# A broadcast load of 128 partitions is cut to 97 in the two attention rounds of a graph network kernel

## The chip, the cores and the metric

One Trainium2 chip, one of its cores. The metric is the device time of one execution in microseconds (us); lower is better. The kernel before takes 8051.86 us, the median of 3 runs (8051.12 to 8052.15).

## The reference

A graph of 3125 nodes with 64 features and 103125 edges, sorted by destination, goes through seven rounds of message passing: one normalised sum, two attention layers, one relational sum and three edge-wise networks with a maximum over each node's edges. The change touches only the attention layers, which the reference computes (twice) as

```python
q = x @ wq + bq; k = x @ wk + bk; v = x @ wv + bv
e = edge_attr @ we
ke = k[src] + e
score = jnp.sum(q[dst] * ke, axis=-1) / jnp.sqrt(jnp.asarray(ke.shape[-1], x.dtype))
smax = jax.ops.segment_max(score, dst, num_segments=n_nodes)
a = jnp.exp(score - smax[dst])
denom = jax.ops.segment_sum(a, dst, num_segments=n_nodes)
alpha = a / denom[dst]
msg = alpha[:, None] * (v[src] + e)
out = jax.ops.segment_sum(msg, dst, num_segments=n_nodes)
out = out + x @ ws + bs
```

## The kernel before, in words

The edges are cut into chunks of EC = 512 (four tiles of 128); there are C = 202 chunks. Every round streams over the chunks. The rows of a chunk hold KA = 97 numbers an edge: 64 features, 32 edge attributes and a one. A segmented sum over an edge's destination runs along the free axis with one VectorE scan (L1341) on 97 partitions, in which the multiplier `decay` is 0 where a new destination starts and 1 elsewhere. Inside a tile `decay` comes from `flags`, one byte an edge, stored in DRAM at the start of the program.

Each engine has a program of its own, and semaphores tie them. A helper (`chunks`) writes each engine's steps with a lag for each stage. In an attention round:

- SyncE (SP) issues the loads of each chunk in `fetch_att`: the one-hot table into `sel` (L816), four windows of the query table into `win_sb` (L822), the edge attributes (L824), and every fourth chunk the penalties `pens_sb` (L814). It runs four chunks ahead of the consumer: `sel` and the windows of chunk c wait for `query_ready` of chunk c-4, and `pens_sb` waits for `ref_ready` of the group of four chunks two groups back.
- Every fourth chunk, SP also issues `fetch_near` (L804), right behind chunk 4g's loads and ahead of the next chunk's: the flags of four chunks (4 x 512 bytes), read from DRAM and broadcast over the partitions of `sel[:, 0:4, ...]`. It goes into one of two halves of `sel`, and has its own semaphore.
- GpSimd (POOL) gathers source rows, TensorE (PE) turns the windows into queries (L1148), DVE makes scores and per group of four chunks a running maximum (L1387 to L1426), ACT makes weights (L1012, L1022) and `decay`.
- ACT reads the flags back in `decays` (L1032), nine chunks behind its newest chunk, through `near_att`, which is `sel[0:KA, ...]`, so 97 partitions. ACT also issues the store of the finished sums (L1049) on its own DMA queue.

SP's instructions run in order, and so do the DMAs of its queue on each DMA engine.

Of the kernel before, what the change touches and what calls it, by code (L numbers as in the profile page):

```python
# [26 lines left out]
P = 128  # L27
TC = 4
EC = TC * P
# [21 lines left out]
KA = D + DE + 1  # L51
# [6 lines left out]
def gnn_kernel(nc, src, typ, wgt, dst_row, dst_prev, dst_tile, first, edge_t, x, W, out):  # L58
    f32, i32, bf16, f8 = mybir.dt.float32, mybir.dt.int32, mybir.dt.bfloat16, mybir.dt.float8e4
    u8 = mybir.dt.uint8  # L60
# [6 lines left out]
    def dram(name, shape, dt):  # L67
        return nc.dram_tensor(name, shape, dt).ap()
# [8 lines left out]
    flags = dram("flags", (C, EC), u8)  # L77
# [3 lines left out]
    with ctx:  # L81
        def sb(name, shape, dt=f32):
            return ctx.enter_context(nc.sbuf_tensor(name, shape, dt))
# [75 lines left out]
        sel = sb("sel", [P, U, 3 * EC], f8)  # L159
# [167 lines left out]
        def wait(eng, *pairs):  # L327

            found = []
            for s, value in pairs:
                if isinstance(value, int) and value <= 0:
                    continue
                if isinstance(s, Signal):
                    s, value = s.sem, value + s.before
                found.append((s, value if isinstance(value, int) else eng.to_reg(value)))
            if not all(isinstance(value, int) for _, value in found):
                eng.wait_ge(pool_pre, PRE_POOL)  # L340
            for s, value in found:
                eng.wait_ge(s, value)
# [361 lines left out]
        def _(sp):  # L704
# [64 lines left out]
            for q in rounds:  # L769
# [28 lines left out]
                def fetch_near(c, s, n):  # L798
                    if s % GC:
                        return  # L800
                    gs_, m = s // GC, min(GC, C - c) if isinstance(c, int) else GC
                    of = slice(c, c + m) if isinstance(c, int) else bass.ds(c, m)
                    wait(sp, (q.decay_ready, 2 * (c - GC)))
                    sp.dma_start(sel[:, 0:m, (1 + gs_) * EC:(2 + gs_) * EC].bitcast(u8),  # L804
                                 flags[of, :].rearrange("(o u) e -> o u e", o=1).to_broadcast([P, m, EC]))\
                        .then_inc(q.near_ready[gs_].sem, 16)

                def fetch_att(c, s, n):
# [49 lines left out]
                if k == SUM:  # L858
                    chunks(sp, q.steps, (0, fetch_batch), (0, fetch_edges), (3, store_edges), (U + 2, store_onehots),
                           ring=2 * U)  # L860
                elif k == REL:
                    chunks(sp, q.steps, (0, fetch_batch), ring=2 * U)
                elif k == ATT:
                    chunks(sp, q.steps, (0, fetch_att), (GC, fetch_near), ring=UA)
                else:
                    chunks(sp, q.steps, (0, fetch_pair))
# [634 lines left out]
```

## Time and profile before

| | |
|---|---|
| median of 3 runs | 8051.86 us |
| the profiled execution | 8052.15 us |
| its span | 8050.2 us |
| TensorE's mean granted clock | 0.837 |
| PE, DVE, ACT, POOL busy | 4278.3, 2503.7, 2071.7, 5546.3 us |
| first and last L804 load | 1181.2 and 3479.4 us |
| DMA packets, bytes | 2187581, 925.65 MB |

Of the span, the two attention rounds are the part from about 1160 to 3490 us. There the granted clock is 1.00 and the DMA engines are busy for about 0.7 of the time on the mean. The span and the execution's own time differ by 2 us, which lies around the span and is no part of the trace.

### The profile page before, as it was taken

Reading aid. Unit: us, or ns where it says so; the run is one execution under the profiler, and the core shown is the slowest. Engines: PE = TensorE matmul, PEld = TensorE weight load, DVE = VectorE, ACT = ScalarE, POOL = GpSimd, SP = SyncE. Lnnn points to the kernel's source line nnn. Section 1 sums busy time; section 2 is a strip of 40 time slices with the busy share of each in tenths; the row PEclk is TensorE's granted clock in tenths of the full one; section 3 lists DMA queues with packets and bytes.
Section 4 is the critical chain, followed back from the end, with each engine's and each line's share of the span. In section 5 each row is a group of like instructions: output and inputs, shape, how many; then the busy total and the mean of one; then the engine's idle time right before and its main releaser. Section 6 shows DMA issues by size and latency. Waiting matters only on the chain.

```text
span 8050.2 us, 123362 instructions
## 1 busy us (share of the span) xinstructions
PE 4278.3 (53%) x24036; PEld 2775.3 (34%) x24036; DVE 2503.7 (31%) x4334; ACT 2071.7 (26%) x6406; POOL 5546.3 (69%) x5874
## 2 busy tenths in 40 slices
PE   3444435555555555566333326666646666466664
PEld 2333324444444444442222213333323333233332
DVE  5444435555535555531333331111111111111112
ACT  1111114444424444431111111111111111111111
POOL 6777757666637666633777757777767777577776
PEclk9999999999999999999999996565555656556565
DMA  5566647777736767622222224444444544344443
GB/s 144 150 150 150 150 102 151 150 151 151 152 87 151 152 152 151 149 61 93 60 59 59 59 60 109 111 112 112 101 96 112 112 111 111 86 112 111 111 111 87
DMA packets 2187581, 925.65 MB, mean 115 GB/s; under 512 B 1607262, under 2 KB 2070694, under 8 KB 2181094
## 3 DMA queue, kind: packets, MB, share of 16 engines
q1 hardware_dynamic: 1078982, 458.38, 23.1%
q10 hardware_dynamic: 921120, 272.38, 14.6%
q0 software_dynamic: 187392, 193.93, 13.3%
q8 instruction: 30, 0.49, 0.0%
q14 instruction: 57, 0.47, 0.0%
HBM read 657.22 MB, written 266.58 MB: 115 GB/s over the span
## 4 chain that ended last, share of the span: by engine, by line
PE 45%; issue 36%; POOL 9%; DVE 4%; DMA 4%; ACT 2%; ACTq 0%; DVEq 0%; POOLq 0%
POOL edges_a L906 8%; PE ps L1213 8%; PE ps L1205 7%; PE ps L1136 6%; PE ps L1132 6%; PE ps L1148 5%; PE ps L1197 4%; PE ps L1122 3%; DMA edges_a<-src_table,idx 3%; PE ps L584 2%; PE ps L1113 1%; PE ps L635 1%; PE ps L577 1%; POOL edges_a L913 1%; PE ps L1181 1%
## 5 line engine op out<-in xcount | busy, mean ns | idle before, releaser
L906 POOL DMA_INDIRECT edges_a<-src_table,idx x4040 | 3821.5, 946 | 1519.6 <-issue 1165.5
L913 POOL DMA_INDIRECT edges_a<-src_table,idx x1616 | 1524.6, 943 | 768.5 <-issue 448.8
L1341 DVE TENSOR_TENSOR_SCAN st<-pen,st,ps 128x512 f32<-128x512 f32 x300 | 383.9, 1280 | 2591.9 <-PE ps L1205 2591.7
L1132 PE MATMUL ps<-ident,edges_a 128*128 128x128 f32 x1212 | 563.5, 465 | 1173.1 <-issue 1024.6
L1213 PE MATMUL ps<-ident,st 64*128 64x64 f32 (+2 forms) x4444 | 926.2, 361 | 430.3 <-issue 395.1
L1122 PE MATMUL ps<-ident,edges_a 128*64 128x128 f32 x1616 | 419.1, 415 | 1255.1 <-DVE edges_a L1359 672.7
L1213 PEld LDWEIGHTS ps<-ident,st 64*128 64x128 f32 (+2 forms) x4444 | 704.9, 215 | 1043.9 <-issue 997.0
L1341 DVE TENSOR_TENSOR_SCAN st<-edges_a,st,ps 64x512 f32<-64x512 fp8e4 x402 | 511.2, 1272 | 874.9 <-issue 475.8
L1132 PEld LDWEIGHTS ps<-ident,edges_a 128*128 128x128 f32 x1212 | 219.3, 181 | 1428.8 <-issue 1266.4
L1040 ACT ACTIVATE edges_a<-ps,b 128x512 f32<-128x512 f32 x303 | 208.2, 687 | 1912.6 <-PE ps L1136 1912.6
L1122 PEld LDWEIGHTS ps<-ident,edges_a 128*64 128x64 f32 x1616 | 216.4, 158 | 1337.7 <-issue 1256.5
L1136 PE MATMUL ps<-sel,win_sb 128*64 128x128 fp8e4 x7272 | 647.7, 313 | 0.0
L1205 PE MATMUL ps<-edges_a,w 128*128 128x512 f32 x606 | 625.5, 1136 | 0.0
L1374 DVE TENSOR_TENSOR prod<-ps,edges_a 128x388 f32<-128x388 f32 x404 | 227.0, 562 | 977.7 <-PE ps L1148 906.8
L976 ACT ACTIVATE hb<-ps 128x256 f32<-128x256 f32 (+1 forms) x808 | 349.9, 433 | 697.3 <-PE ps L1213 671.1
L1341 DVE TENSOR_TENSOR_SCAN st<-decay,st,ps 97x512 f32<-97x512 f32 x402 | 511.7, 1273 | 8.9 <-PE ps L1197 8.7
L1022 ACT ACTIVATE weighted<-edges_a,weight 128x97 f32<-128x97 f32 x1616 | 473.2, 364 | 83.4 <-ACT hb L976 75.8
L1197 PE MATMUL ps<-ident,weighted 128*97 128x128 f32 x1616 | 461.5, 439 | 56.8 <-issue 48.8
L1148 PE MATMUL ps<-win_sb,sel 128*128 128x97 bf16 x4848 | 474.6, 283 | 31.4 <-DMA win_sb<-dst_table 31.4
L1136 PEld LDWEIGHTS ps<-sel,win_sb 128*64 128x64 bf16 x7272 | 357.4, 152 | 267.5 <-issue 263.3
L1148 PEld LDWEIGHTS ps<-win_sb,sel 128*128 128x128 fp8e4 x4848 | 425.8, 143 | 53.0 <-DMA win_sb<-dst_table 33.1
L1197 PEld LDWEIGHTS ps<-ident,weighted 128*97 128x97 f32 x1616 | 341.8, 278 | 85.1 <-issue 66.0
(189 smaller groups left out, 3531.6 us busy)
## 6 DMA issues: line engine op xcount, KB each, us to landing
states_sum<-hb ACTq DMA_DIRECT2D x1010, 128.0 KB
win_sb<-dst_table SPq DMA_DIRECT2D x1616, 72.8 KB
edges_a<-src_table,idx POOLq DMA_INDIRECT x5656
states_att<-hb ACTq DMA_DIRECT2D x404, 194.0 KB
win_sb<-dst_table ACTq DMA_DIRECT2D x1212, 48.0 KB
win_sb<-dst_table SPq DMA_DIRECT2D x1212, 48.0 KB
dst_b<-in_dst_row SPq DMA_DIRECT2D x50, 1024.0 KB, 5.7
sel<-onehots SPq DMA_DIRECT2D x303, 128.0 KB
```

What stands on the lines that cost most here:

```text
L906: pool.indirect_dma_start(rows[:, s, j * D:(j + 1) * D], None, srcs[q.r], bass.IndirectOffsetOnAxis(ap=idx[:, s, j:j + 1], axis=0))\
L913: pool.indirect_dma_start(xe_a[:, s, j * KA:j * KA + D], None, srcs[q.r], bass.IndirectOffsetOnAxis(ap=idx_a[:, s, j:j + 1], axis=0))\
L976: nc.scalar.activation(hb[:, v, 0:TC * kw], bank(BACK, s)[:, 0:TC * kw], ACT.Copy)\
L1022: last = nc.scalar.activation(weighted[:, s % V, j * KA:(j + 1) * KA], xe_a[:, s, j * KA:(j + 1) * KA], ACT.Copy, scale=weight[:, gs_, o + ...
L1122: last = nc.tensor.matmul(bank(TURNED, s)[0:D, j * P:(j + 1) * P], rows[:, s, j * D:(j + 1) * D], ident[:, :], is_transpose=True, start=Tr ...
L1132: nc.tensor.matmul(bank(TURNED, s)[:, at_j], rows[:, s, j * P:(j + 1) * P], ident[:, :], is_transpose=True, start=True, stop=False)
L1136: last = nc.tensor.matmul(bank(TURNED, s)[h * D:h * D + D, at_j], win_pair(s, j, h)[:, i * D:(i + 1) * D], sel[:, s, h * EC + j * P:h * EC ...
L1148: last = nc.tensor.matmul(bank(TURNED, s)[:, j * KA:(j + 1) * KA], sel[:, v, j * P:(j + 1) * P], win_att(v, j)[:, i * KA:(i + 1) * KA], st ...
L1197: last = nc.tensor.matmul(bank(QUERY, s)[0:KA, j * P:(j + 1) * P], weighted[:, s % V, j * KA:(j + 1) * KA], ident[:, :], is_transpose=True ...
L1205: nc.tensor.matmul(bank(QUERY, s), w2[:, q.r - 4, :], xe[:, s, :], start=True, stop=True).then_inc(q.lifted.sem, 1)
L1213: last = nc.tensor.matmul(bank(BACK, s)[:, j * w:(j + 1) * w], st[0:w, s % V, j * P:(j + 1) * P], ident[0:w, 0:w], is_transpose=True, star ...
L1341: nc.vector.tensor_tensor_scan(st[0:w, s % V, :], d0, d1, init, op0, op1).then_inc(q.st_ready.sem, 1)
```

## The change

The broadcast of the flags in `fetch_near` writes 97 partitions instead of 128. Nothing else is changed. The consumer reads partitions 0 to 96 in both kernels. The instructions of all engines stand in the same order and number; only the shape of this one DMA differs, 97x4x512 for 128x4x512 (and x2x512 for the last group of a round).

```diff
                     wait(sp, (q.decay_ready, 2 * (c - GC)))
-                    sp.dma_start(sel[:, 0:m, (1 + gs_) * EC:(2 + gs_) * EC].bitcast(u8),
-                                 flags[of, :].rearrange("(o u) e -> o u e", o=1).to_broadcast([P, m, EC]))\
+                    sp.dma_start(sel[0:KA, 0:m, (1 + gs_) * EC:(2 + gs_) * EC].bitcast(u8),
+                                 flags[of, :].rearrange("(o u) e -> o u e", o=1).to_broadcast([KA, m, EC]))\
                         .then_inc(q.near_ready[gs_].sem, 16)
```

This is the place on SP, from the last two loads of a group's first chunk (a window of the query table, the edge attributes) over the flags load to the next chunk's one-hot table and the read of its window starts:

```order
 L822 DMA win_sb<-dst_table 128x291
 L824 DMA edges_a<-edge_rows 128x4x32
-L804 DMA sel<-flags 128x4x512
+L804 DMA sel<-flags 97x4x512
 L816 DMA sel<-onehots 128x512
 L818 TENSOR_LOAD first_i
```

Nothing moved: the load keeps its place, with another shape.

## Rows read from the trace of the kernel before

**Rows 1.** The page's list of DMA issues: loads of the flags.

```profile
sel<-flags SPq DMA_DIRECT2D x100, 256.0 KB
sel<-flags SPq DMA_DIRECT2D x2, 128.0 KB
```

**Rows 2.** Stretches of the attention rounds; columns as its second line says.

```profile
core 0: us, PE busy (x) PEld busy (x) DVE busy (x) ACT busy (x) POOL busy (x), PEclk, DMA share, GB/s
1788.00:1810.00 22.00, 12.85 (x88) 10.64 (x88) 11.32 (x22) 10.43 (x38) 15.03 (x16) 1.00 0.72 150
```

**Rows 3.** Timeline of one group: start us, us, engine, line, what, count.

```profile
1777.28 1.19 PE L1148 MATMUL ps<-win_sb,sel 128*128 128x97 bf16 x12
1783.05 0.34 DVE L1423 SCALAR_TENSOR_TENSOR ref<-pens_sb,ps,seg_max 16x128 f32<-16x128 f32 x1 [0.25 <-PE ps L1178]
...
1785.58 1.16 PE L1148 MATMUL ps<-win_sb,sel 128*128 128x97 bf16 x12
...
1799.17 1.19 PE L1148 MATMUL ps<-win_sb,sel 128*128 128x97 bf16 x12
...
1807.66 1.16 PE L1148 MATMUL ps<-win_sb,sel 128*128 128x97 bf16 x12
...
1809.16 0.61 ACT L1032 ACTIVATE decay<-sel 97x508 f32<-97x508 fp8e4 x1
```

**Rows 4.** Timeline of SP's DMA issues in the same group.

```profile
1783.64 0.33 SPq L814 DMA_DIRECT2D pens_sb<-pens  x1
...
1788.33 0.38 SPq L804 DMA_DIRECT2D sel<-flags  x1
1789.03 0.35 SPq L816 DMA_DIRECT2D sel<-onehots  x1
1789.97 1.90 SPq L822 DMA_DIRECT2D win_sb<-dst_table  x4
...
1799.99 0.38 SPq L824 DMA_DIRECT2D edges_a<-edge_rows  x1
1805.58 0.33 SPq L814 DMA_DIRECT2D pens_sb<-pens  x1
...
1810.13 0.40 SPq L804 DMA_DIRECT2D sel<-flags  x1
```

**Rows 5.** The DMA queues in 1770 to 1792 us: packets, MB, share of 16 engines.

```profile
DMA packets 8066, 3.26 MB, mean 148 GB/s; under 512 B 4834, under 2 KB 7811, under 8 KB 8066
...
q1 hardware_dynamic: 5448, 1.94, 40.9%
q10 hardware_dynamic: 2112, 0.79, 14.2%
q0 software_dynamic: 506, 0.52, 13.9%
```

**Rows 6.** The DMA queue in 8044.5 to 8047 us: a store of 128 partitions.

```profile
q1 hardware_dynamic: 528, 0.13, 23.3%
...
out_x<-xn SPq DMA_DIRECT2D x1, 128.0 KB
```

**Rows 7.** The DMA queue in 8048.5 to 8050.2 us: the last store, 53 partitions.

```profile
q1 hardware_dynamic: 54, 0.01, 3.5%
```

**Rows 8.** Stretches in that last store; columns as rows 2.

```profile
8048.60:8048.80 0.20, 0.00 (x0) 0.00 (x0) 0.00 (x0) 0.00 (x0) 0.00 (x0) 0.50 0.03 6
...
8049.00:8049.20 0.20, 0.00 (x0) 0.00 (x0) 0.00 (x0) 0.00 (x0) 0.00 (x0) 0.50 0.08 18
```

**Rows 9.** Timeline of SP: the issue of that last store.

```profile
8047.97 0.30 SPq L500 DMA_DIRECT2D out_x<-xn  x1
```

**Rows 10.** A stretch of the start, mostly 512-byte rows; columns as rows 2.

```profile
6.00:7.00 1.00, 0.00 (x0) 0.00 (x0) 0.86 (x1) 0.00 (x0) 1.00 (x1) 1.00 1.14 323
```

**Rows 11.** Timeline of SP's DMA issues at the start.

```profile
4.05 0.63 SPq L706 DMA_DIRECT2D wgt_sb<-in_wgt  x1
4.72 1.11 SPq L706 DMA_DIRECT2D xn<-in_x  x1
5.88 6.76 SPq L706 DMA_DIRECT2D wq<-in_q_w  x1
12.68 0.43 SPq L706 DMA_DIRECT2D wq<-in_q_b  x1
```

**Rows 12.** The DMA queue in 12 to 13 us.

```profile
q1 hardware_dynamic: 825, 0.21, 92.2%
```

**Rows 13.** Who waited for the window loads of L822: us, times.

```profile
  PE ps L1148: 31.4, 8
```

**Rows 14.** Issues of ACT's stores of the sums (timeline).

```profile
1790.54 0.42 ACTq L1049 DMA_DIRECT2D states_att<-hb  x1
```

**Rows 15.** The page's list of DMA queues: SP's.

```profile
q1 hardware_dynamic: 1078982, 458.38, 23.1%
```

## The prediction

> **What bounds the kernel now.** I read the page's list of DMA issues first, for how often the changed load runs: 100 times with four chunks (256 KB) and twice with two [rows 1]. So whatever it costs or saves is paid about 100 times, once in a group of four chunks of the two attention rounds.
>
> Next comes the timeline of one group, for its period and what sets it. From one flags load to the next 21.80 us pass (1788.33 to 1810.13) [rows 4], and the group's first query comes 21.89 us after that of the group before (1777.28, 1799.17) [rows 3]. The reader is to see where PE waits: after the first query at 1777.28 the next starts only at 1785.58, since maxima, references and weights of the group before are worked out between. None of this is a wait for the flags. The window loads are hardly waited for either: PE lost 31.4 us to them in 8 waits in the whole program [rows 13].
>
> Then SP's own queue, since the changed DMA is issued there. SP issues without a pause from the penalties at 1783.64 to the edge attributes at 1799.99 + 0.38, and then idles until 1805.58 [rows 4]. It is held there by `ref_ready` (the reference of the group before is made at 1783.05, and 1783.64 follows) [rows 3, 4]. That is 5.21 us of spare time in 21.80, and 16.59 us of work. The loads have slack at their consumers: `sel` and windows issued right behind the flags (1789.03 to 1791.87) are used by the query at 1807.66, and the flags issued at 1788.33 are first read at 1809.16, 20.8 us later [rows 3, 4].
>
> Last the DMA engines. In a group they carry 8066 packets and 3.26 MB, and are busy 40.9 + 14.2 + 13.9 = 69% of the time, on the mean of all 16 [rows 5]. The stretch of one group says the same, 0.72, with TensorE at a granted clock of 1.00 [rows 2].
>
> **The change, part by part.** What it removes: 31 of 128 partitions, 31 x 4 = 124 packets of 512 bytes a group. At the queue's mean of 0.409 x 16 x 22 us / 5448 = 26.4 ns a packet [rows 5] that is 3.3 us of one engine, 0.2 us if spread over 16, of engines that are 30% idle and that nobody waits for. By itself it is worth nothing, and at most 0.2 us x 100 = 20 us.
>
> What it adds is in how the load is spread. The trace has one DMA with a partition count that shares no factor with 16: the program's last store, 53 rows. It shows 54 packets, 53 rows and one for the semaphore, where the store of 128 partitions (512 rows of 256 bytes) shows 528, that is 512 and 16 [rows 6, 7]. Its packets took 3.5% of 16 engines for 1.7 us, 0.95 us of engine time in all, 17.6 ns each, and in its full stretches the share is 0.08 and 18 GB/s [rows 7, 8]; 23.3% x 16 x 2.5 us / 528 = 17.7 ns is the same packet on 16 engines [rows 6]. So the 53 rows went through one engine, one after another. 97 is prime as 53 is, and I expect its 388 packets and one for the semaphore to go through one engine too. The Trainium skill says so as a rule ("DMA: Bandwidth & Descriptors", section "Why a DMA increments its semaphore by 16 and not by 1"): a copy runs on the largest number of engines up to 16 that divides the slowest dimension of both sides, 127 partitions run on one. By that rule this load has one engine; by a plain count of bytes it would be a quarter cheaper. The 53-row store agrees with the rule.
>
> How long that one engine needs. 512-byte rows at the start flow at 323 GB/s, 20.2 GB/s an engine, 25.4 ns a row [rows 10]; with 26.4 ns from above, 389 packets take 9.9 to 10.3 us. The same engine has to serve its share of the other two queues, which is 14.2 + 13.9 = 28% of the time [rows 5]; if all of that lies beside it, 10.3 / 0.72 = 14.3 us, if none, 9.9. I take 12, half way, since part of the share is packets that wait themselves. From issue to the first packet the last store took about 0.7 us (8047.97 to the stretch from 8048.60) [rows 8, 9], and older loads stand ahead, so I take 1 us. The flags then land near 1788.33 + 13 = 1801.3, at the latest about 1804. They are read at 1809.16, so their own wait stays hidden.
>
> What is queued behind them is not so surely hidden. At the start SP issues the load of `xn`, 24 x 128 rows of 256 bytes, 192 for an engine. The next DMA, a small one of 64 rows, took 6.76 us to issue (5.88 to 12.64), where its neighbours take 0.43 to 1.11 [rows 11], and in the stretch from 12 to 13 us only 825 of the 3088 packets of `xn` and its follower are left [rows 12]. So SP stood still until the descriptors of the large load had nearly all been taken. With 389 on one engine, the `sel` load behind the flags (1789.03) should be held in the same way until about the flags' last packet, 1788.33 + 1 + 12 less about a microsecond that may remain in the queue: near 1801. SP has then lost about 11.5 us out of its row, and its spare 5.21 us take up less than half. The sum for a group: 16.59 us of SP work and 11.5 us held, 28.1 us against 21.80, +6.3. The ends are 16.6 + 9.2 = 25.8 (+4.0; 9.9 + 1 us, less 0.7 to the next issue and 1 left in the queue) and 16.6 + 13.6 = 30.2 (+8.4; 14.3 us and nothing left in the queue). SP is late next, and not compute: PE, DVE and ACT have 12.85, 11.32 and 10.43 us in 22 [rows 2], and their chain of 21.8 us runs beside the hold, on chunks already loaded.
>
> Over 100 groups, less the first ones of a round where SP is ahead anyway: +6.2 x 100 = +620 us, from +400 to +840. The sum is made against the profiled execution, 8052.15 us, which is 0.3 us above the median of the runs: 8672, rounded to 8670.
>
> **Rivals.**
>
> A, the delay stays in the one engine. For: after the start no issue on SP took nearly as long. Against: rows 11. Then SP goes on, and only this engine's share of later loads is late. `sel` and windows for 1807.66 would land near 1804, in time. What can still decide is that engine's load a group: 0.69 x 22 = 15.2 us less 33 packets and plus 389, 356 x 26.4 ns = 9.4 us, gives 24.6 us against 21.80, +280 us in 100 groups. By bytes alone it is (3.26 MB / 16 + 183 KB) / 20.2 GB/s = 19.1 us, which hides. So 8052 to 8330; I take 8200.
>
> B, ACT is held too. ACT issues the store of its sums at 1790.54 [rows 14], between the loads. If its issue waits behind the same descriptors, ACT stands still until about 1801, 10.8 us, and with it decay, weights and everything in the group's chain; the period becomes 21.8 + 10.8 = 32.6 us, +1080, 9130 us. For: two engines may share what makes descriptors. Against: no row shows an ACT issue that was held. The same page of the Trainium skill says (section "Queues, rings and completion order") that SP and ACT have no descriptor generator of their own; nothing in this trace tests it.
>
> C, the change is no cost, and a small gain if anything. This is the case on the other side: the load spreads over all 16 engines as before, or the engines' 30% idle time and the 18.6 us between issue and use swallow it. It decides if the flags are done within about 6 us, the spare time of SP; then the time is 8052 less 0 to 20 us. For: three slacks in the group. Against: rows 7 and 8.
>
> **How the numbers follow.** SP held: 0.50, 8670 us (8450 to 8890). A: 0.28, of which 0.05 end within 0.2%. B: 0.12. C: 0.10, of which 0.02 are faster by more than 0.2%. 0.2%, 16 us, is about what a measurement of this kernel can tell from no change. So faster 0.02, same 0.13, slower 0.85. The range of 8 in 10 leaves out C, the hidden part of A and the far half of B: 8090 to 9100.
>
> **What would show it.** One engine: in the page the packets of queue q1 fall from 1078982 [rows 15] by 124 x 100 + 62 x 2 = 12524 rows and 15 x 102 = 1530 semaphore packets, 14054 in all; if the load still used 16 engines, only the 12524 would go. SP held: a `sel` issue (L816) behind each flags load of 8 us or more, flags loads 26 to 30 us apart, no idle time before the penalties, and PE waiting for window loads. A: L816 at 0.35 us as before, the period under 25 us. B: L1049 issues of up to 10 us on ACT. C: the period of 21.8 us unchanged. I am wrong if the flags' one engine is not seen, or if SP's issue is not where the time is lost.

## The result

The kernel with the 97-partition load takes 8439.59 us (median of 4 runs, 8436.26 to 8450.4) against 8051.49 us before (median of 4): a ratio of 1.0484, with a 95% interval of 1.0467 to 1.0503. It moves 31 partitions less for each flags load and is 388 us slower.

The page of the kernel after:

```profile
span 8432.2 us, 123362 instructions
...
PEclk9999985555555555555555555566655556565655
...
q1 hardware_dynamic: 1064928, 451.96, 21.9%
...
PE 30%; issue 29%; SPq 21%; POOL 9%; DMA 7%; DVE 3%; ACT 1%; ACTq 0%; POOLq 0%; DVEq 0%
SPq L816 10%; POOL edges_a L906 8%; PE ps L1205 6%; PE ps L1136 6%; SPq L822 6%; PE ps L1132 5%; PE ps L1213 4%; DMA edges_a<-src_table,idx 3%; PE ps L1122 3%; DMA sel<-flags 2%; PE ps L584 2%; SPq L824 2%; SPq L818 2%; PE ps L1113 1%; DMA win_sb<-dst_table 1%
```

The reader is to see two things. SP's queue fell from 1078982 packets [rows 15] to 1064928, by 14054: 12524 rows of 512 bytes and 1530 packets for the semaphores, 15 for each of the 102 loads. So each flags load has one semaphore packet, and one engine carries it. And SP's DMA issues (`SPq`) make up 21% of the chain that ended last. L816 alone, the issue that stands right behind the flags load, has 10%. The chain of the kernel before has no issue of SP in it:

```profile
PE 45%; issue 36%; POOL 9%; DVE 4%; DMA 4%; ACT 2%; ACTq 0%; DVEq 0%; POOLq 0%
```

SP's DMA issues in the same stretch as [rows 4] (start us, us, engine, line, what, count), kernel after:

```profile
1791.30 0.34 SPq L814 DMA_DIRECT2D pens_sb<-pens  x1
...
1795.85 0.29 SPq L804 DMA_DIRECT2D sel<-flags  x1
1796.45 9.24 SPq L816 DMA_DIRECT2D sel<-onehots  x1
1806.47 1.88 SPq L822 DMA_DIRECT2D win_sb<-dst_table  x4
...
1816.34 0.38 SPq L824 DMA_DIRECT2D edges_a<-edge_rows  x1
1817.09 0.34 SPq L814 DMA_DIRECT2D pens_sb<-pens  x1
...
1821.35 0.29 SPq L804 DMA_DIRECT2D sel<-flags  x1
1821.87 9.16 SPq L816 DMA_DIRECT2D sel<-onehots  x1
```

The issue of `sel` takes 9.24 us instead of 0.35, the idle time ahead of the penalties (1799.99 + 0.38 to 1805.58 in [rows 4]) is gone, and from one flags load to the next 25.50 us pass instead of 21.80. Over the 100 intervals inside the two rounds the mean is 25.47 us against 21.55, worked out from the starts of L804 (the first ones of each round are shorter, since SP runs ahead there, and so is the last one). That is 3.92 x 100 = 392 us; the spans differ by 8432.2 - 8050.2 = 382 us, and the remaining 10 us lie where the rounds start and end.

PE now waits for the windows that are issued behind the held `sel`. The timeline of PE and then what its line waited for, kernel after:

```profile
1799.40 1.19 PE L1148 MATMUL ps<-win_sb,sel 128*128 128x97 bf16 x12
1811.70 1.14 PE L1148 MATMUL ps<-win_sb,sel 128*128 128x97 bf16 x12 [3.76 <-DMA win_sb<-dst_table]
...
  PE ps L1148: 406.9, 107
```

The gap between a group's first query and its second was 8.30 us in [rows 3] (1777.28 to 1785.58) and is 12.30 here. Waits of PE for the window loads rose from 31.4 us in 8 [rows 13] to 406.9 in 107. That is (406.9 - 31.4) / 100 = 3.8 us a group, the lost time by another view.

### The profile page after: what moved, and what is told of

It is laid out like the page before. It is cut to its first block, busy times and chain, and to the rows that moved or that the text cites. A ratio compares the mean times of both kernels' runs of the same rounds, so it can differ in the third digit from the quotient of the medians.

```text
span 8432.2 us, 123362 instructions
## 1 busy us (share of the span) xinstructions
PE 4261.9 (51%) x24036; PEld 2772.4 (33%) x24036; DVE 2506.4 (30%) x4334; ACT 2090.8 (25%) x6406; POOL 5548.3 (66%) x5874
## 3 DMA queue, kind: packets, MB, share of 16 engines
q1 hardware_dynamic: 1064928, 451.96, 21.9%
## 4 chain that ended last, share of the span: by engine, by line
PE 30%; issue 29%; SPq 21%; POOL 9%; DMA 7%; DVE 3%; ACT 1%; ACTq 0%; POOLq 0%; DVEq 0%
SPq L816 10%; POOL edges_a L906 8%; PE ps L1205 6%; PE ps L1136 6%; SPq L822 6%; PE ps L1132 5%; PE ps L1213 4%; DMA edges_a<-src_table,idx 3%; PE ps L1122 3%; DMA sel<-flags 2%; PE ps L584 2%; SPq L824 2%; SPq L818 2%; PE ps L1113 1%; DMA win_sb<-dst_table 1%
## 5 line engine op out<-in xcount | busy, mean ns | idle before, releaser
L1148 PE MATMUL ps<-win_sb,sel 128*128 128x97 bf16 x4848 | 472.1, 282 | 406.9 <-DMA win_sb<-dst_table 406.9
L1032 ACT ACTIVATE decay<-sel 97x508 f32<-97x508 fp8e4 x404 | 253.0, 626 | 651.0 <-DVE st L1341 601.2
```

The source lines that it names most:

```text
L1148: last = nc.tensor.matmul(bank(TURNED, s)[:, j * KA:(j + 1) * KA], sel[:, v, j * P:(j + 1) * P], win_att(v, j)[:, i * KA:(i + 1) * KA], st ...
```

## The experiments

Two theories had to be told apart. S: SP is held at the issue behind the flags load while one engine works off its 389 descriptors (one for each row of 512 bytes and one for the semaphore), and a group lasts the longer of the old 21.8 us and SP's row, 16.6 us of work and the hold. E: the hold is by the way, and what costs is one engine's load or the late landing of what stands behind it. A third, N, is plainer: a load on fewer than 128 partitions is slow.

Each run was timed and profiled, and each differs from the kernel after in what its diff shows. Lines of a diff that are left out are marked with `...`. The ratios are to the kernel before.

**112 partitions.**

```diff
-    sel[0:KA, 0:m, ...] <- flags ... .to_broadcast([KA, m, EC])
+    sel[0:112, 0:m, ...] <- flags ... .to_broadcast([112, m, EC])
```

> The flags load writes 112 partitions instead of 97: 16 x 7, so all 16 engines, 28 rows and a semaphore packet each. Theory S (SP's row: a group of four chunks lasts the longer of 21.8 us and 16.6 us of SP work plus the time for which the issue behind the flags load is held, and the hold comes from 389 descriptors in one engine's ring): no hold, L816 at 0.35 us everywhere, period 21.8 us, 8050 us, same as before. Rival N (any partition count below 128 is slow, for instance since the load is no longer a full tile): 8440 us.

8052.72 us, a ratio of 0.9999 (0.9989 to 1.0009). L816 is back at a median of 0.33 us behind the flags loads. N is out: it is not the smaller tile. The page's row of SP's queue:

```profile
q1 hardware_dynamic: 1072518, 455.07, 23.0%
```

The packets are 1072518, 6464 fewer than before, and 16 x 404 = 6464 rows: all 16 semaphore packets are there again.

**122 partitions.** As above with 122, which is 2 x 61.

> 122 partitions, 2 x 61: two engines, 244 rows and a semaphore packet each. In the changed kernel some 290 of 389 packets had gone, at about 28.5 ns each, when SP went on, so about 95 remain in the ring at release. Theory S: hold (245 - 95) x 28.5 ns = 4.3 us, below SP's spare time of 5.2 us, so 8050 us although L816 shows holds of 4 to 5 us. If nothing may remain in the ring the hold would be 7 us and the period 23.6 us, 8230 us. Rival E (one engine's load and late landings set the period, SP's hold is by the way): that engine has 15.2 + 212 x 28.5 ns = 21.2 us a group, just hidden, and loads behind the flags land late: 8050 to 8150 us.

8057.4 us, ratio 1.0005 (0.9995 to 1.0015). SP's issues:

```profile
1812.61 0.34 SPq L816 DMA_DIRECT2D sel<-onehots  x1
...
1816.53 0.31 SPq L804 DMA_DIRECT2D sel<-flags  x1
1817.07 5.22 SPq L816 DMA_DIRECT2D sel<-onehots  x1
```

The hold is there, 5.19 us in the median, and costs nothing: SP has 5.21 us to spare, and the mean interval of the flags loads is 21.63 us. A hold below the spare time is hidden, as S wants it. The hold is somewhat longer than the 4.3 us expected.

**127 partitions.** As above with 127, a prime.

> 127 partitions, a prime like 97: one engine with 508 rows and a semaphore packet, 120 packets more than the changed kernel, and one partition fewer than the kernel before. Theory S: hold 9.1 + 120 x 28.5 ns = 12.5 us, period 16.6 + 12.5 = 29.1 us, 8050 + 7.2 x 100 = 8780 us. Rival N (the number of partitions matters, not its factors): near 8050 us. Rival E: engine load 15.2 + 476 x 28.5 ns = 28.8 us, so also near 8750 us.

8802.93 us, ratio 1.0931 (1.0912 to 1.0949). One partition fewer than the kernel before, and 751 us slower:

```profile
1797.12 0.29 SPq L804 DMA_DIRECT2D sel<-flags  x1
1797.64 12.61 SPq L816 DMA_DIRECT2D sel<-onehots  x1
...
1826.37 0.29 SPq L804 DMA_DIRECT2D sel<-flags  x1
1826.98 13.02 SPq L816 DMA_DIRECT2D sel<-onehots  x1
```

The mean interval is 29.13 us, the median hold 12.81. S: 16.59 + 12.81 - 0.35 = 29.05. N falls here once more. E fits this number too, so the next two were needed.

**The flags load ahead of the chunk's other loads.** 97 partitions.

```diff
-    chunks(sp, q.steps, (0, fetch_att), (GC, fetch_near), ring=UA)
+    chunks(sp, q.steps, (GC, fetch_near), (0, fetch_att), ring=UA)
```

> The changed kernel (97 partitions) with fetch_near ahead of fetch_att in SP's step, so the flags load is issued ahead of the penalties of the next group, where SP had its idle time before, and not behind that chunk's loads. Nothing is left out. Theory S: the held instruction is now L814 (penalties), for about 9 us; SP's row has the same sum, 16.6 + 9 = 25.6 us, and the time stays at 8440 us within 30. Rival E (what costs is that sel and windows right behind the flags land late): the flags are gone earlier against the compute's own waiting stretch and the period falls to 22 to 24 us, 8100 to 8300 us.

8460.28 us, ratio 1.0503 (1.0486 to 1.0521), so as slow as the kernel after. The held instruction is another one:

```profile
1797.26 0.29 SPq L804 DMA_DIRECT2D sel<-flags  x1
1797.90 9.75 SPq L814 DMA_DIRECT2D pens_sb<-pens  x1
1807.96 0.36 SPq L816 DMA_DIRECT2D sel<-onehots  x1
...
1823.46 0.29 SPq L804 DMA_DIRECT2D sel<-flags  x1
```

L814 takes 9.33 us in the median, `sel` 0.36, and the mean interval is 25.68 us. Whatever DMA is next in SP's row is held; the sum of the row is what counts, and the place of the load in the group is not. The run also rules out that ACT waits for flags that land late: here a group's flags are first read 26.4 us after their issue in the median, against 13.9 in the kernel after (from the starts of L804 and L1032), and the kernel is no faster.

**The edge attributes issued by ACT.** 97 partitions; SP has four issues less in a group, and the DMA engines carry the same bytes.

```diff
-                    wait(sp, (q.weighted, c - UA + 1))
-                    sp.dma_start(xe_a[...], edge_rows[...]).then_inc(q.edge_ready[s].sem, 16)
+                def edges_att(c, s, n):
+                    wait(act, (q.weighted, c - UA + 1))
+                    act.dma_start(xe_a[...], edge_rows[...]).then_inc(q.edge_ready[s].sem, 16)
...
-                    chunks(act, ..., (0, indices_att), ...)
+                    chunks(act, ..., (0, indices_att), (1, edges_att), ...)
```

Among the lines left out, ACT also waits once, ahead of the first of the two rounds, until the edge rows are stored in DRAM.

> The changed kernel (97 partitions), with the load of the edge attributes (L824) issued by ACT one step later in place of SP; nothing is left out, and the DMA engines carry the same. SP's row loses four issues of 0.38 us and their gaps, about 0.62 us each, 2.5 us a group. Theory S (SP's row of 16.6 us and the hold of 9.1 us is the period): 25.5 - 2.5 = 23.0 us, 8440 - 250 = 8190 us, and the hold stays near 9 us. Rival E (late landings or one engine's load set the period): 8440 us within 30, since the engine carries the same.

8288.98 us, ratio 1.0292 (1.0275 to 1.031): 151 us less than the kernel after, where E expected no gain. The mean interval is 23.97 us. But the gain is smaller than the 250 us expected, and the row shows why:

```profile
1805.48 0.29 SPq L804 DMA_DIRECT2D sel<-flags  x1
1806.09 10.36 SPq L816 DMA_DIRECT2D sel<-onehots  x1
1817.22 1.91 SPq L822 DMA_DIRECT2D win_sb<-dst_table  x4
```

The hold grew from 9.13 to 10.24 us in the median. The row without the hold shrank by 2.5 us as expected, and 1.1 us came back in the hold. That the edge rows, now on ACT's queue (`q10`), take turns with the flags on the same engine would explain it. The queues in 6 us of a hold in the kernel after, and in 4 us of a hold here:

```profile
q0 software_dynamic: 149, 0.15, 25.4%
q1 hardware_dynamic: 221, 0.11, 7.0%
...
q0 software_dynamic: 115, 0.11, 15.6%
q1 hardware_dynamic: 106, 0.05, 4.8%
q10 hardware_dynamic: 66, 0.02, 2.0%
```

SP's queue moved 37 packets a microsecond with ACT's queue silent, and 27 beside it. In the last 5 us of every hold between 1300 and 2200 us it is 169 packets against 144 in the mean, with none and 89 of ACT's queue beside them. This fits, but no run changes it alone.

**The flags load issued by ACT.** 97 partitions, `fetch_near` moved from SP's steps to ACT's, behind `decays` of the same step; ACT also waits once a round until the flags are stored in DRAM.

```diff
-    chunks(sp, q.steps, (0, fetch_att), (GC, fetch_near), ring=UA)
+    chunks(sp, q.steps, (0, fetch_att), ring=UA)
...
-    chunks(act, ..., (0, indices_att), (B + LW + 2, states_out), ...)
+    chunks(act, ..., (0, indices_att), (GC, fetch_near), (B + LW + 2, states_out), ...)
```

> The changed kernel with the 97-partition flags load issued from ACT's queue, behind its decays of the same step, instead of SP's; nothing is left out. Theory S with a hold that belongs to the issuer's own queue: SP's L816 is back at 0.35 us, the next DMA issue on ACT (L1049) is held for about 9 us less what ACT does between the two, and since ACT is in the chain of 21.8 us the period becomes 28 to 31 us, 8650 to 8950 us. Rival G (the two queues share what makes descriptors, and a full ring holds both): SP's L816 is held as well, 8800 us or more. Rival H (ACT has time to spare there): near 8050 us.

8960.17 us, ratio 1.1122 (1.1104 to 1.1141). The timeline of ACT's and SP's issues around one hold (line numbers of this kernel, in which `sel` is loaded at L806 and the windows at L812):

```profile
1812.77 0.28 ACTq L1039 DMA_DIRECT2D sel<-flags  x1
...
1813.40 9.01 ACTq L1049 DMA_DIRECT2D states_att<-hb  x1
1813.66 0.35 SPq L806 DMA_DIRECT2D sel<-onehots  x1
1814.63 1.88 SPq L812 DMA_DIRECT2D win_sb<-dst_table  x4
1822.60 0.21 ACT L991 ACTIVATE kept_row<-run_diff 1x16 f32<-1x16 f32 x1 [8.93 <-issue]
```

ACT's next DMA is held for 9.01 us, and in these 9 us SP issues five DMAs at their usual 0.35 and 0.47 us. SP's `sel` issues took 0.34 us in the median of the whole run and 1.06 at most. So the hold belongs to the queue that issued the load, and the queues do not hold one another. It also shows the price where the issuer has no spare time: 909 us instead of 388. The median hold of ACT is 9.32 us, and 21.80 + 9.32 - 0.40 = 30.7 us against a mean interval of 31.09: the hold is added whole to the group. The time lies 10 us above the range that was expected, 8650 to 8950.

**Two loads, 96 partitions and 1.**

```diff
+                    for a, b in ((0, 96), (96, KA)):
-                    sp.dma_start(sel[0:KA, ...], ... .to_broadcast([KA, m, EC])).then_inc(..., 16)
+                        sp.dma_start(sel[a:b, ...], ... .to_broadcast([b - a, m, EC])).then_inc(..., 16)
...
```

The semaphore of the flags now counts 32 for each pair of loads, and ACT waits for 32.

> The 97 partitions in two DMAs, 96 (six for each of 16 engines) and 1 (one engine, 4 rows). Nothing is left out. Theory S: no hold; SP's row grows by one issue of 0.5 us, inside its 5.2 us to spare; 8050 us, same as before within 8 us. Rival N (97 partitions are the cost, however cut): 8440 us.

8050.77 us, ratio 0.9996 (0.9986 to 1.0005). The same 97 partitions cost nothing when all but one go through 16 engines. Each of the two flags loads takes 0.58 us to issue in the median. My expectation had one engine for the single partition; the packets of SP's queue, 1066862, are 12120 fewer than before, that is 12524 rows less and 404 semaphore packets more, 4 for each load of four chunks and 2 for each of two: with one partition the load was spread by its chunks.

**111 partitions.** 3 x 37.

> 111 partitions, 3 x 37: three engines, 148 rows and a semaphore packet each. The holds so far, 5.19, 9.13 and 12.81 us at 245, 389 and 509 descriptors, lie on a line of 28.9 ns for each descriptor over about 70. Theory S: hold (149 - 70) x 28.9 ns = 2.3 us, period 21.8 us, 8053 us. If a number of engines that is no power of two were served in another way (one engine): 444 descriptors, hold 10.8 us, 8600 us.

8055.57 us, ratio 1.0002 (0.9993 to 1.0012). The hold is 3.13 us in the median, 0.8 more than expected, and hidden. The kernels that differ only in the number of partitions:

| partitions | engines | descriptors an engine | median issue behind the flags, us | mean interval, us | time, us |
|---|---|---|---|---|---|
| 128 (before) | 16 | 33 | 0.35 | 21.55 | 8051.49 |
| 112 | 16 | 29 | 0.33 | 21.54 | 8052.72 |
| 111 | 3 | 149 | 3.13 | 21.58 | 8055.57 |
| 122 | 2 | 245 | 5.19 | 21.63 | 8057.4 |
| 97 (after) | 1 | 389 | 9.13 | 25.47 | 8439.59 |
| 127 | 1 | 509 | 12.81 | 29.13 | 8802.93 |

The engine counts are read from the semaphore packets: for 111, 122 and 127 partitions SP's queue has 1070788, 1075130 and 1077048 packets, which are the rows that each leaves out and 13, 14 and 15 semaphore packets less for each of 102 loads. From 245 to 509 descriptors the issue grows by 7.62 us, 28.9 ns a descriptor.

## Why the prediction was right, and where its numbers were not

- **One engine: shown.** The fall by exactly 14054 packets, and the table. The Trainium skill ("DMA: Bandwidth & Descriptors", section "Why a DMA increments its semaphore by 16 and not by 1") says that the number of engines is the largest up to 16 that divides the slowest dimension longer than 1. The runs agree with it in every row: 16, 3, 2, 1 and 1 engines for 112, 111, 122, 97 and 127 partitions, and 4 for the one partition with four chunks behind it.
- **The removed bytes are worth nothing: shown** by 112 partitions, 0.9999.
- **SP is held and its row becomes the bound: shown.** 16.59 + 9.13 - 0.35 = 25.37 us against 25.47 measured; the same sum gives 29.05 for 29.13 with 127 partitions, and hides a hold of 5.19. Moving the load within the row made the kernel 21 us slower and not faster; taking work from the row made it 151 us faster.
- **The size of the hold: mis-sized.** The sum had 11.5 us lost and a period of 28.1; the lost time was 9.13 - 0.35 = 8.8. I had 1 us to the first packet, 12 us for the load on its engine, with some interleaving, and took about a microsecond off for what may remain when SP goes on. The load itself was sized well: the runs give 28.9 ns a descriptor, 11.2 us for 389. In the eight groups of the kernel after in which ACT waited for the flags, they landed 12.8 to 16.6 us after their issue, 13.8 in the median, where the sum had 13. One such group:

```profile
2632.59 0.30 SPq L804 DMA_DIRECT2D sel<-flags  x1
2633.20 8.81 SPq L816 DMA_DIRECT2D sel<-onehots  x1
...
2646.26 0.63 ACT L1032 ACTIVATE decay<-sel 97x508 f32<-97x508 fp8e4 x1 [0.64 <-DMA sel<-flags]
```

SP goes on at 2633.20 + 8.81 = 2642.01, and the flags are there at 2646.26, 4.3 us later. In the eight groups this time is 3.7 to 4.5 us, and in the eleven of the run with 127 partitions 3.8 to 4.3. So the term that failed is the microsecond left when SP goes on, taken from the start of the program [rows 11, 12]: the flags land about 4 us after that moment. Part of it is packets. SP's queue in 1797.85 to 1805.69 us, the end of the hold that starts at 1796.45, kernel after:

```profile
q1 hardware_dynamic: 275, 0.14, 6.6%
```

A few packets of the load had gone before, so some 100 of the 389 were still to come, an estimate of 3 us at 28.9 ns each. A line through the three longest holds crosses zero near 67 descriptors; at 149 the hold is 3.13 us where this line has 2.4, so the line is not the whole law below 245. With 8.8 us in the sum the forecast would have been 16.59 + 8.8 - 21.80 = +3.6 us a group, 8410 us; with 11.5 it was 8670. The measured time lies just under the band of 8450 to 8890 that I gave for this case, and inside the range; the flags loads are 25.5 us apart, just under the 26 to 30 forecast. The band's upper end has a slip: with the terms of its lower end the loss is 14.3 + 1 - 0.7 = 14.6 us and not 13.6, so +9.4 a group and some 8990 us.

- **Rival A fell** (the delay stays in the engine): its own sum of the engine's load, 24.6 us, is near the measured 25.5 by chance, but it has no hold, and with less work on SP and the same load on the engine the time fell by 151 us.
- **Rival B fell**: the run with the flags on ACT's queue shows SP free while ACT is held, and in the kernel after L1049 never took more than 0.47 us in the two rounds (shortest, median and longest in ns):

```profile
L1049 ACTq DMA_DIRECT2D states_att<-hb x404: 378/384/472, 1215.4 to 3889.2; - x135
```

The Trainium skill says on the same page (section "Queues, rings and completion order") that SP and ACT have no descriptor generator of their own. What waits here is one queue alone, and the runs do not show more of it.

- **Rival C fell**: the load does not spread over 16 engines, and the flags land 13.8 us after their issue and not within 6.
- **PE waits for windows: forecast and shown,** 123 waits of its matmuls and weight loads together, against 16.
- **The flags' own wait stays hidden: forecast and shown.** Who waited for the flags in the kernel after (us, times):

```profile
  ACT decay L1032: 7.6, 8
```

## What to carry to other kernels

Before cutting a DMA to the partitions that are used, take the largest number up to 16 that divides the count: 112 or 96 partitions keep all engines, 97 or 127 use one. Then compare the descriptors of one engine at about 29 ns each (rows of 512 bytes here; no other size was run) with the spare time of the queue that issues it, since its next DMA, whatever it is, waits for most of them; here the first 5 us were free and each microsecond beyond cost about a microsecond in every group. A count with no good factor can be split into two DMAs, 96 and 1, for one more issue.

## What I had not expected

TensorE's granted clock in the attention rounds fell from 1.00 to 0.50 in the kernel after, its lower level of 1.2 GHz. PE was busy for 59% of the rounds before and 50% after. Stretches of a round before and after, columns as rows 2:

```profile
1200.00:2280.00 1080.00, 636.16 (x4277) 525.75 (x4278) 559.17 (x1015) 519.61 (x1824) 733.09 (x777) 1.00 0.70 149
...
1200.00:2480.00 1280.00, 634.67 (x4318) 529.76 (x4317) 565.18 (x1020) 536.76 (x1851) 737.65 (x782) 0.50 0.62 125
```

It looked like a second cost, and was none. The run with two loads, 96 and 1, in the same stretch:

```profile
1200.00:2280.00 1080.00, 635.73 (x4281) 525.49 (x4280) 560.09 (x1014) 520.73 (x1828) 732.88 (x777) 0.50 0.69 146
```

It has 0.50 too, at a PE as busy as before (635.73 of 1080 us, 59%), and takes 8050.77 us. And the kernel with 122 partitions had 1.00 in its first attention round and 0.50 in the second, at one and the same pace:

```profile
1200.00:2280.00 1080.00, 636.04 (x4284) 525.51 (x4284) 559.97 (x1016) 520.05 (x1827) 734.20 (x779) 1.00 0.76 149
2500.00:3400.00 900.00, 528.82 (x3565) 436.30 (x3563) 464.06 (x838) 432.28 (x1517) 616.62 (x655) 0.50 0.76 150
```

PE runs 3.97 and 3.96 matmuls a microsecond in the two. Nor does the fall belong to the changed load: in 19 executions of the kernel before, timed beside the first experiments, the mean granted clock of the whole execution lay anywhere from 0.61 to 0.84, and the times from 8051.04 to 8055.61 us. What makes the clock fall in one execution and not in another stays open. That it cost nothing in these rounds is shown by the times.
